# GpSimd's powers ahead of its waits for transfers, and value in another PSUM bank

### What is the reference?

```python
x = x + conv_ref(ln_c(x))              # both orientations; per token:
#   t = ln0(x); t = t + (silu(ln1(t))) @ W_out
#   wht = ln2(t) @ W_whiten
#   t + sigmoid(wht @ W_recep) * (relu(wht @ W_key)**2 @ W_value)
t = tokens(x)
probs = softmax(ln_t(t) @ router_w + router_b)
top_p, top_i = top_k(probs, 2); top_p /= sum(top_p)
t = t + sum_k top_p[k] * (ln_t(t) @ expert_w[top_i[k]] + expert_b[top_i[k]])
```

### What was edited?

In GpSimd's step the wait for var_eps, the second power and the shift product come before the waits for experts_added, y_sum_ready and halves_added, which now stand together; behind them come the marker, the addition of x1 and the addition of quarters. Value moves from bank 2 (the second bank of the pair that VectorE's tile 2 uses) to bank 5 (the first of the pair of ScalarE's tile 1). So value waits for ScalarE's weighting, the key product's third block waits for gated_kv, and the fifth and sixth expert chunks share one wait.

```diff
-        turn_a, att, value, turn_b = bank[0], bank[1], bank[2], bank[7]
+        turn_a, att, value, turn_b = bank[0], bank[1], bank[5], bank[7]
...
                     if live(s - 5):
-                        wait_weighted(pe, s - 5, 2)
-                    else:
-                        wait_for(pe, gated_kv_ready, s - 4)
+                        wait_weighted(pe, s - 5, SCALAR_TILE)
...
+                        if j == 2:
+                            wait_for(pe, gated_kv_ready, s - 3)
...
-                        elif c == 5:
-                            if live(s - 3):
-                                wait_for(pe, gated_kv_ready, s - 3)
-                            else:
-                                wait_weighted(pe, g - 1, 2)
...
-                if live(s - 6) and not direct(s - 6):
-                    wait_for(pool, experts_added, s - 6, 16)
-                    wait_for(pool, y_sum_ready, s - 7, 16)
-                    pool.tensor_tensor(paced[:, 2, q:q + 1], ...)
-                    slot = (q - 6) % UNROLL
-                    add_tokens(weighted[:, slot, 0], x1[:, slot]..., y_sum_ready)
-
                 if statistics_rows(s):
                     pool.wait_ge(var_eps_ready, count(s + 1))
-                if not direct(s - 5):
-                    wait_for(pool, halves_added, s - 5, 16)
                 if live(s) or live(s - 1):
...
                     pool.tensor_tensor(shift[:, rows], neg_mean[:, rows], rstd[:, rows], ALU.mult).then_inc(shift_t_ready, 1)
+                if live(s - 6) and not direct(s - 6):
+                    wait_for(pool, experts_added, s - 6, 16)
+                    wait_for(pool, y_sum_ready, s - 7, 16)
+                if not direct(s - 5):
+                    wait_for(pool, halves_added, s - 5, 16)
+                if live(s - 5) or live(s - 6):
+                    pool.tensor_tensor(paced[:, 2, q:q + 1], ...)
+                if live(s - 6) and not direct(s - 6):
+                    slot = (q - 6) % UNROLL
+                    add_tokens(weighted[:, slot, 0], x1[:, slot]..., y_sum_ready)
                 if live(s - 5) and not direct(s - 5):
                     add_halves((q - 5) % UNROLL, 2, quarters_added)
```

More of the change, by code:

```diff
@@ L920, in step @@
                     pool.tensor_tensor(shift[:, X1], neg_mean[:, X1], rstd[:, X1], ALU.mult).then_inc(shift_x1_ready, 1)
-                if live(s - 6) and not direct(s - 6):
-                    wait_for(pool, experts_added, s - 6, 16)
-                    wait_for(pool, y_sum_ready, s - 7, 16)
-                    pool.tensor_tensor(paced[:, 2, q:q + 1], minus_half[:, 0, 0:1], minus_half[:, 0, 0:1], ALU.add)
-                    slot = (q - 6) % UNROLL
-                    add_tokens(weighted[:, slot, 0], x1[:, slot].rearrange("p t c -> p (t c)"), y_sum_ready)
                 if statistics_rows(s):
                     pool.wait_ge(var_eps_ready, count(s + 1))
-                if not direct(s - 5):
-                    wait_for(pool, halves_added, s - 5, 16)
                 if live(s) or live(s - 1):
@@ L940, in step @@
                     pool.tensor_tensor(shift[:, rows], neg_mean[:, rows], rstd[:, rows], ALU.mult).then_inc(shift_t_ready, 1)
+                if live(s - 6) and not direct(s - 6):
[4 more added lines that the diff above has]
+                if live(s - 5) or live(s - 6):
+                    pool.tensor_tensor(paced[:, 2, q:q + 1], minus_half[:, 0, 0:1], minus_half[:, 0, 0:1], ALU.add)
+                if live(s - 6) and not direct(s - 6):
+                    slot = (q - 6) % UNROLL
+                    add_tokens(weighted[:, slot, 0], x1[:, slot].rearrange("p t c -> p (t c)"), y_sum_ready)
                 if live(s - 5) and not direct(s - 5):
```

### What did one profiled run look like?

The page is one execution under the profiler, slowest core; times in us unless marked ns, Lnnn a source line. Parts: engine busy times, 40 slices in busy tenths (PEclk is TensorE's granted clock), DMA queues, the critical chain, the costliest instruction groups (busy, mean ns, idle before and its releaser), DMA issues.

```text
span 2171.4 us, 49211 instructions
## 1 busy us (share of the span) xinstructions
PE 2112.3 (97%) x13404; PEld 1843.4 (85%) x13404; DVE 1947.6 (90%) x6548; ACT 1791.3 (82%) x4356; POOL 1122.1 (52%) x1550
## 2 busy tenths in 40 slices
PE   4999999999999999999999999999999999999998
PEld 2888888888888888888888888888888888888887
DVE  5898999999999999999999999999999999999975
ACT  3888888888888888888888888888888888888874
POOL 1355555555555555555555555555555555555543
PEclk8999999999999999999999999999999999999999
DMA  2488998998998998998899899899899899889977
GB/s 66 88 161 169 179 177 173 177 180 172 177 178 174 176 180 172 177 180 171 174 181 177 171 177 178 174 178 177 172 177 180 173 176 179 173 172 180 174 147 141
DMA packets 241032, 366.88 MB, mean 169 GB/s; under 512 B 27363, under 2 KB 159715, under 8 KB 224868
## 3 DMA queue, kind: packets, MB, share of 16 engines
q0 software_dynamic: 91008, 297.84, 73.9%
q1 hardware_dynamic: 149988, 68.63, 12.6%
HBM read 35.01 MB, written 33.55 MB: 32 GB/s over the span
## 4 chain that ended last, share of the span: by engine, by line
PE 55%; POOL 14%; issue 13%; DMA 10%; DVE 4%; ACT 3%; POOLq 1%; SPq 0%; DVEq 0%; ACTq 0%
PE psum L435 14%; DMA weighted<-weighted 10%; PE psum L376 9%; PE psum L377 9%; PE psum L378 9%; POOL rstd L937 7%; PE psum L410 6%; PE psum L498 3%; PE psum L506 3%; ACT z L558 2%; PE psum L463 2%; DVE bn L700 2%; PE psum L462 2%; POOL rstd L918 2%; POOL weighted L891 1%
## 5 line engine op out<-in xcount | busy, mean ns | idle before, releaser
L558 ACT ACTIVATE z<-t,shift,rstd 128x128 f32<-128x128 f32 x1024 | 420.6, 484 | 172.3 <-POOL shift L940 172.3
L435 PE MATMUL psum<-wvalue,squared 128*128 128x128 f32 x4096 | 532.5, 278 | 1.1 <-issue 0.6
L435 PEld LDWEIGHTS psum<-wvalue,squared 128*128 128x128 f32 x4096 | 486.9, 192 | 45.9 <-DVE weighted L841 40.4
L841 DVE TENSOR_TENSOR weighted<-psum,gates 128x1024 f32<-128x1024 f32 x384 | 465.4, 1212 | 52.3 <-PE psum L378 40.1
L376 PE MATMUL psum<-exp_hi,z_hi 128*128 128x512 f32 x1024 | 417.2, 407 | 1.0 <-DVE weighted L841 1.0
L377 PE MATMUL psum<-exp_lo,z_hi 128*128 128x512 f32 x1024 | 406.5, 397 | 0.0
L378 PE MATMUL psum<-exp_hi,z_lo 128*128 128x512 f32 x1024 | 404.9, 395 | 0.0
L887 POOL DMA_DIRECT2D weighted<-weighted x378 | 398.6, 1060 | 4.1 <-issue 4.0
L937 POOL TENSOR_TENSOR rstd<-var_eps,minus_half 128x12 f32<-128x12 f32 (+1 forms) x129 | 330.5, 2562 | 36.2 <-DVE var_eps L710 36.2
L599 ACT ACTIVATE relu<-psum 128x512 f32<-128x512 f32 x512 | 305.1, 596 | 16.2 <-PE psum L378 2.6
L604 ACT ACTIVATE squared<-relu 128x512 f32<-128x512 f32 x512 | 308.7, 632 | 0.0
(11 more groups left out here) (99 smaller groups left out, 4214.4 us busy)
## 6 DMA issues: line engine op xcount, KB each, us to landing
weighted<-weighted POOLq DMA_DIRECT2D x126, 1024.0 KB, 9.0
weighted<-weighted POOLq DMA_DIRECT2D x126, 512.0 KB, 4.7
x_in<-in_x SPq DMA_DIRECT2D x512, 64.0 KB, 2.2
t<-x_tok POOLq DMA_DIRECT2D x128, 256.0 KB, 6.0
out<-y_out SPq DMA_DIRECT2D x512, 64.0 KB, 1.6
weighted<-weighted POOLq DMA_DIRECT2D x126, 256.0 KB, 6.8
weighted<-x POOLq DMA_DIRECT2D x126, 256.0 KB, 4.0
raw_exp<-in_expert_w SPq DMA_DIRECT2D x1, 512.0 KB
```

What stands on the lines that cost most here:

```text
L435: last = pe.matmul(value[:, t * C:(t + 1) * C], squared[:, j, t * P:(t + 1) * P], wvalue[:, j, :], start=(j == 0), stop=(j == HB - 1))
L558: last = act.activation(dst[:, t, :], src[:, t, :], ACT.Identity, bias=shift[:, row, t:t + 1], scale=rstd[:, row, t:t + 1])
L841: dve.tensor_tensor(weighted[:, q, :, t * C:(t + 1) * C], expert_pairs[t % PAIRS].rearrange("p (e c) -> p e c", e=E), gates[:, t, :].unsqu ...
```

### How long did it take before?

| what | value |
|---|---|
| profiled execution, and its span | 2173.21 us, 2171.4 us |
| busy share of the span | PE 97%, PEld 85%, DVE 90%, ACT 82%, POOL 52% |
| granted TensorE clock, mean | 0.995 |
| the software DMA queue's share of 16 engines' span | 73.9% |
| powers of L937 | 129, starting from 15.1 to 2117.4 us, 2562 ns mean |
| wait of ACT's z (L558) for POOL's shift (L940) | 172.3 us |
| wait of POOL's marker L924 for DMA weighted | 371.7 us |

### Faster or slower?

The kernel now needs 2.5% less time.

The changed kernel took 2118.77 us (median of 4 runs, 2116.33 to 2119.25) beside 2172.65 us for the kernel before on the same chip: ratio 0.9752, interval 0.9739 to 0.9764. That is 54 us less, inside the predicted range and faster than its middle.

What follows compares the result with a forecast made beforehand. The prediction took TensorE, busy for 97% of the span, as the bound. It subtracted 20 us for late z and 20 us for value's wait: 2173 - 20 - 20 = 2133 us; it predicted 2135 us, range 2110 to 2160.

Steps and rivals of the forecast that it cites:

- TensorE bounds this kernel: Whole kernel: TensorE is busy for 97% of the span, and the rest is stall of two kinds.
- should not take over: GpSimd's chain: about 2.8 us shorter with DMA transfers kept in order and number, so it would not become the bound.
- The first term: TensorE's waits for a late z: power starting at about 1012.6 instead of 1016.01 saves 0.16 us a step, 20 us.
- a step of 16.26 us that looked undisturbed: TensorE's step from 1000.84 to 1017.10, taken as free of disturbance and set against a mean step of 16.42 us.
- The second term: Value's wait for VectorE's tile, 0.35 us in nearly every step, 40.4 us in all: about half counted, some 20 us.
- a weight load of 0.19 us is hidden there: At value's wait for VectorE's tile: the load would be hidden anyway, so only about half of 40.4 us counts.
- the new wait of the key product for gated_kv: TensorE's key product after the bank move: the wait falls some 1.8 us after gated_kv is ready.
- The way to slower: GpSimd: y addition after the halves, quarters delayed, next step late by more than the power saved; about 2185 us, slower 0.05.

### Why was the prediction right in its time and wrong in its sum?

**What caused the gain.** GpSimd's second power stood inside a closed circle: quarters issued, landed, last pair issued, landed, addition of x1 issued, power (2.6 us), shift, quarters again. In the kernel before, that circle set the step, although GpSimd was busy for only 52% of the span. Its parts fill the step: between 300 and 1900 us the trace has, in the mean, 4.70 us for the quarters' landing, 1.10 us to the issue of the last pair, 6.79 us for its landing and 3.79 us to the next quarters (power and shift are in that), together 16.38 us, the mean turn. The second power itself waited for VectorE only 7 times (total us, times, longest us):

```profile
POOL rstd L937 <- DVE var_eps L710: 36.2, 7, 17.8
```

Taking the power out, and putting it where it waits only for its variance, took the time with GpSimd's new order alone from 2169.68 to 2137.96 us (ratio 0.9856). A spare power of as many columns put back into the circle, with the real one left early, gave 2278.72 us against 2118.77 us.

**"TensorE bounds this kernel" was the step that failed.** I took 97% busy for the bound and put GpSimd's waits for transfers down as a delay of z, not as a loop with a length of its own. With value's new bank alone, which frees TensorE's stream and leaves GpSimd as it was, the time stayed (ratio 0.9995, 0.9986 to 1.0005): the gap at value vanished and the waits for z grew from 42.9 and 34.2 us to 50.1 and 58.2 us. The profile had shown the circle: the marker ahead of x1's addition waited for a transfer 126 times, and the chain that ended last, 55% TensorE, held POOL 14%, issue 13% and DMA 10%. That the time came out inside the range was in part luck: the change shortens the circle and TensorE's stream in one move, and the forecast took GpSimd's chain for something that "should not take over" when it already set the step. The Trainium skill (Perfetto Trace Analysis, Identifying the Most-Contended Engine) ranks engines by occupancy, TensorE by MFU and the busy share of its weight loads (here 85%), and says of the most contended "Optimize this engine first". Of the four engines GpSimd has the lowest share, 52%, and with its transfers it set the step; the measurement decides.

**The two gains do not add as two stalls; the second waits for the first.** I summed 20 us for the power and 20 us for the bank. The bank is worth nothing alone (ratio 0.9995) and 18.2 us (by the spans, 2135.5 to 2117.3) once the order is changed.

**The first term, 20 us for an earlier z, was too small: with the new order alone 32 us were measured.** I took a step of 16.26 us that looked undisturbed as what TensorE needs. With the order alone the step is 16.13 us: in that "undisturbed" step the second transpose still came 0.14 us late for z, without an idle row. The mean step of 16.42 us took in the ends of the run; between 300 and 1900 us it is 16.38 us, and 16.38 less 16.13 is 0.25 us, over 128 steps 32 us.

**The second term, 20 us for value's bank, held in size once the order was changed: 18.2 us measured.** Of the 0.35 us that the profile listed ahead of value only 0.15 us a step was lost (16.13 to 15.98). The forecast's reason, that a weight load of 0.19 us is hidden there, fits this number but was not tested by itself. ScalarE's tile was weighted in time, and the new wait of the key product for gated_kv shows nowhere.

**The way to slower, that the grouped waits delay the quarters by more than the power saved, came only in part.** The quarters do land later, after 6.17 us in place of 4.70 us, and they are issued 0.6 us behind the addition of x1 in place of 3.5 us; whether the second is the reason for the first was not tested. So the circle did not become 2.8 us shorter, as the forecast had it, but by some 1.3 us (estimate: 6.17 us, 1.14 us to the last pair's issue, 6.56 us for its landing and, at the least, 1.24 us to the next quarters make 15.1 us). That still leaves room: a spare power of 2.26 us put back into the circle lengthened the turn to 17.31 us, 1.33 us over 15.98, so about 0.9 us had been spare (estimate from these numbers).

**Early matters too.** Out of the circle is not enough: with the power moved behind the issue of the quarters instead, the time was 2179.49 us (ratio 1.0035 to the kernel before). There shift hung on the landing of the last pair, and the circle was 16.46 us long again without the power in it, its quarters landing after 7.08 us against 6.17 us in the changed kernel. A spare power in that very place, with the real one early, cost nothing that the runs resolve (ratio 0.9767 against 0.9752, intervals overlapping), so the power's busy time there is not the reason. The change does both things in one move. Left open: how a late z goes with slower transfers, and whether the grouping matters by itself, which wasn't tried.

### What carries over to other kernels?

Look for circles that pass through transfers: an engine that issues a DMA, waits for it and issues the next is bound by the sum of that turn, however idle it looks, and what stands between a landing and the next issue adds to that sum. Taking it out can bring less than its length: here the next transfer then landed later, and some 1.3 us was left of 2.8 us. Put work that hangs on other inputs elsewhere, ahead of the waits if somebody needs its result early, or behind the issue if nobody does. And before adding up stalls, ask whether another loop would take over: try each part alone, since a freed engine may only wait longer at its next meeting.

### What did the runs show of the hardware?

A power that follows a DMA issue of GpSimd is recorded longer: 2.27 us for 12 columns when nothing was issued just before, 2.60 us where one issue's record overlapped it, and 2.96 us where an issue of 1.20 us had begun 0.56 us earlier, so 0.64 us overlapped. The excess of 0.69 us is about the overlap, as if the power waited for the descriptors to be written. The Trainium skill (Perfetto Trace Analysis, DMA Instruction — SWDGE (GPSIMD)) says that DSPs of GpSimd generate the descriptors and that the record's end is the end of that; the overlap agrees, though no run here shows the DSPs themselves.
